# An attention and expert kernel: the score matmuls' second product on 64 rows of high keys, two key chunks side by side

### What does this kernel compute?

```python
q_r = jnp.einsum('bshq,hqr->bhsr', q_big, W_qr)      # R = 64
k_r = jnp.einsum('bld,hdr->bhlr', kv_r, W_kr)
scores = jnp.einsum('bhsr,bhlr->bhsl', q_r, k_r)
attn = jax.nn.softmax(scores, axis=-1)
ctx_c = jnp.einsum('bhsl,bld->bhsd', attn, kv_r)
ctx_lat = jnp.einsum('bhsd,hkd->bhsk', ctx_c, w_kc_kv)
```

### What was edited?

For heads 2 to 15 of each batch the low query part is multiplied with the high keys alone, on 64 rows instead of 128; the product of low queries and low keys falls away there. The matmuls of two chunks are written together: two of 128 rows with the high queries, then two of 64 rows with the low queries, one on each half of the rows, into two banks. For that the high keys of a head's odd chunks are placed on the other half of the rows than those of the even chunks. The first two heads keep 128 rows. A pair waits for the exponentials of both its chunks' previous contents. The written orders of TensorE, VectorE, ScalarE and GpSimd are changed in several places; no other work is added or taken away.

```diff
                 high, low = (f32(t[:, 0:width]) for t in new_keys)
+                upper, lower = (slice(R, P), slice(0, R)) if i == 0 else (slice(0, R), slice(R, P))
                 sp.wait_ge(kr_lo, n * 2 + (i + 5))
-                sp.dma_start(a[0:R], high[0:R]).then_inc(a_placed, 16)
-                sp.dma_start(a[R:P], low[0:R]).then_inc(a_placed, 16)
-                sp.dma_start(b[R:P], high[R:P]).then_inc(b_placed, 16)
-                sp.dma_start(b[0:R], low[R:P]).then_inc(b_placed, 16)
+                sp.dma_start(a[lower], high[0:R]).then_inc(a_placed, 16)
+                sp.dma_start(a[upper], low[0:R]).then_inc(a_placed, 16)
+                sp.dma_start(b[upper], high[R:P]).then_inc(b_placed, 16)
+                sp.dma_start(b[lower], low[R:P]).then_inc(b_placed, 16)
...
-            def scores(at, t, c):
-                lo, width, _ = CHUNKS[c]
-                if t == 0 and c == 0:
+            def scores(at, t, half):
+                chunks = (2 * half, 2 * half + 1)
+                if t == 0 and half == 0:
...
-                    pe.wait_ge(exp_done, at.n * 16 + (4 * t + c - 3))
+                    pe.wait_ge(exp_done, at.n * 16 + (4 * t + chunks[1] - 3))
                 q = [w[:, t * P:(t + 1) * P] for w in qc[at.p]]
-                k = kr[at.two][at.p][:, lo:lo + width]
-                nc.tensor.matmul(score_bank[:, c, 0:width], q[0], k, start=True, stop=False)
-                nc.tensor.matmul(score_bank[:, c, 0:width], q[1], k, start=False, stop=True).then_inc(scores_ready, 1)
+                for c in chunks:
+                    lo, width, _ = CHUNKS[c]
+                    nc.tensor.matmul(score_bank[:, c, 0:width], q[0], kr[at.two][at.p][:, lo:lo + width], start=True, stop=False)
+                for c in chunks:
+                    lo, width, _ = CHUNKS[c]
+                    side = (c + at.p) % 2
+                    rows = slice(0, P) if at.h < 2 else slice(side * R, (side + 1) * R)
+                    nc.tensor.matmul(score_bank[:, c, 0:width], q[1][rows], kr[at.two][at.p][rows, lo:lo + width],
+                                     start=False, stop=True).then_inc(scores_ready, 1)
...
                 score(2, 0)
                 turned(1, 0)
-                score(2, 1)
+                turned(1, 1)
                 if after:
                     chain_b(n + 1, 1)
-                score(2, 2)
-                turned(1, 1)
+                score(2, 1)
                 turned(1, 2)
-                score(2, 3)
...
```

More of the change, by code:

```diff
@@ L364, in head @@
                     rotary_low(n + 1)
-                if at.has(2):
-                    keys_low(n + 2, at.p)
                 if at.has(-1):
@@ L373, in head @@
                     rope_low(n + 1, 0)
+                if at.has(2):
+                    keys_low(n + 2, at.p)
+                if at.has(1):
                     rope_low(n + 1, 1)
@@ L535, in head, with score @@
                 here, before, after, later = at.has(0), at.has(-1), at.has(1), at.has(2)
-                def score(t, c):
+                def score(t, half):
                     if here:
-                        scores(at, t, c)
+                        scores(at, t, half)
                 def turned(t, g):
@@ L551, in head @@
                     keys_between(at, 0)
-                score(0, 1)
                 turned_before(0)
                 turned_before(1)
-                score(0, 2)
+                score(0, 1)
                 if before:
                     context(n - 1, 0, 2)
-                score(0, 3)
                 turned_before(2)
@@ L568, in head @@
                 score(1, 0)
-                score(1, 1)
                 turned(0, 0)
@@ L573, in head @@
                 turned(0, 1)
-                score(1, 2)
-                score(1, 3)
+                score(1, 1)
                 if before:
@@ L603, in head @@
                     context(n, 0, 0, at.h == 0)
+                turned(2, 0)
                 score(3, 0)
@@ L608, in head @@
                 score(3, 1)
-                turned(2, 0)
                 turned(2, 1)
-                score(3, 2)
                 if here:
@@ L615, in head @@
                 turned(2, 3)
-                score(3, 3)
                 if after:
@@ L747, in exps @@
                                                  accum_out=sums[:, at.p, t, c:c + 1]).then_inc(exp_done, 1)
+                if after:
+                    rotary_weights_hi(n + 1)
                 if later:
@@ L752, in head @@
                 turned_before(1)
+                turned_before(2)
                 if before:
                     context_hi(n - 1, 0)
-                turned_before(2)
                 turned_before(3)
@@ L762, in head @@
                     hi(qk[0][:], item_bank[:]).then_inc(qa_hi, 1)
-                if after:
-                    rotary_weights_hi(n + 1)
                 turned(0, 0)
@@ L776, in head @@
                 turned(0, 2)
-                if later:
-                    key_weights_hi(n + 2, at.p)
                 turned(0, 3)
@@ L782, in head @@
                 turned(1, 0)
+                if later:
+                    key_weights_hi(n + 2, at.p)
                 turned(1, 1)
                 turned(1, 2)
-                if later:
-                    query_weights_hi(n + 2)
+                turned(1, 3)
                 if before:
                     context_hi(n - 1, 1)
-                turned(1, 3)
                 if after:
@@ L793, in head @@
                 exps(2)
+                turned(2, 0)
+                if later:
+                    keys_hi(at, 1)
                 if after:
                     chain_hi(n + 1, 2)
-                turned(2, 0)
                 turned(2, 1)
+                turned(2, 2)
                 if later:
-                    keys_hi(at, 1)
-                turned(2, 2)
+                    query_weights_hi(n + 2)
                 turned(2, 3)
@@ L998, in head @@
                 maximum(0, 0)
+                maximum(0, 1)
                 if later:
@@ L1002, in head @@
                 turned_before(1)
-                maximum(0, 1)
                 maximum(0, 2)
@@ L1025, in head @@
                     low(qk[1][:], item_bank[:], qk[0][:]).then_inc(qa_lo, 1)
-                maximum(1, 2)
                 turned(0, 0)
                 turned(0, 1)
+                maximum(1, 2)
                 maximum(1, 3)
-                if before:
-                    reciprocal(n - 1, 1 - at.p)
                 shift(1)
@@ L1034, in head @@
                 turned(0, 3)
+                if before:
+                    reciprocal(n - 1, 1 - at.p)
                 if after:
@@ L1043, in head @@
                 turned(1, 1)
+                turned(1, 2)
                 maximum(2, 2)
-                turned(1, 2)
+                turned(1, 3)
                 maximum(2, 3)
-                turned(1, 3)
                 if before:
@@ L1050, in head @@
                 shift(2)
-                if after:
-                    chain_rope(n + 1, 2)
                 if before:
@@ L1056, in head @@
                     add_output(n - 1, 1 - at.p, 0, at.h == 1)
+                if after:
+                    chain_rope(n + 1, 2)
+                if before:
                     add_output(n - 1, 1 - at.p, 1, at.h == 1)
+                turned(2, 0)
                 maximum(3, 0)
-                turned(2, 0)
-                turned(2, 1)
+                maximum(3, 1)
                 if later:
                     keys_lo(at, 1)
-                maximum(3, 1)
+                turned(2, 1)
+                turned(2, 2)
                 maximum(3, 2)
                 maximum(3, 3)
-                turned(2, 2)
+                shift(3)
                 turned(2, 3)
-                shift(3)
                 if after:
```

### Where does the old version spend its time?

The page is one execution under the profiler, slowest core; times in us unless marked ns, Lnnn a source line. Parts: engine busy times, 40 slices in busy tenths (PEclk is TensorE's granted clock), DMA queues, the critical chain, the costliest instruction groups (busy, mean ns, idle before and its releaser), DMA issues. The chain is left out here.

```text
span 2683.1 us, 45555 instructions
## 1 busy us (share of the span) xinstructions
PE 2397.2 (89%) x14696; PEld 2147.0 (80%) x14696; DVE 1998.5 (74%) x3984; ACT 1624.2 (61%) x4177; POOL 912.5 (34%) x742
## 2 busy tenths in 40 slices
PE   5999999988999999879999999799999997459754
PEld 4899899966999999858999998679999996448643
DVE  5888888877888888768888888778888886354322
ACT  3666676646777767647767767467677765323321
POOL 1333333312344433114433333133333331433222
PEclk8999999998999999979999999899999999569868
DMA  3222222122222222122222221222222215335443
GB/s 124 65 65 65 65 65 65 47 82 64 65 56 55 55 57 58 60 65 55 55 57 60 55 61 45 79 55 56 60 56 58 55 48 217 108 116 189 128 130 121
DMA packets 113791, 204.08 MB, mean 76 GB/s; under 512 B 15572, under 2 KB 58968, under 8 KB 111512
## 3 DMA queue, kind: packets, MB, share of 16 engines
q1 hardware_dynamic: 107304, 178.34, 22.7%
q0 software_dynamic: 5680, 18.62, 2.4%
q10 hardware_dynamic: 576, 4.19, 0.4%
HBM read 123.96 MB, written 31.20 MB: 58 GB/s over the span
## 5 line engine op out<-in xcount | busy, mean ns | idle before, releaser
L673 ACT ACTIVATE eT_hi<-turn_bank 128x512 fp32r<-128x512 f32 (+1 forms) x1024 | 485.0, 513 | 307.0 <-PE turn_bank L483 303.6
L864 DVE TENSOR_TENSOR eT_lo<-turn_bank,eT_hi 128x512 fp32r<-128x512 f32 (+1 forms) x1024 | 570.2, 583 | 121.3 <-ACT eT_hi L673 118.6
L983 DVE TENSOR_REDUCE mx<-score_bank 128x1 f32<-128x402 f32 (+1 forms) x1024 | 554.0, 566 | 100.0 <-PE score_bank L468 99.4
L745 ACT ACTIVATE e<-score_bank,nmax 128x402 f32<-128x402 f32 (+1 forms) x1024 | 591.2, 594 | 11.6 <-DVE nmax L988 11.6
L483 PE MATMUL turn_bank<-ident,e 128*128 128x128 f32 (+1 forms) x3328 | 465.4, 273 | 14.6 <-DVE eT_lo L864 13.5
L467 PE MATMUL score_bank<-kr,qc_hi 128*128 128x402 f32 (+1 forms) x1024 | 402.4, 393 | 31.1 <-ACT e L745 11.1
L483 PEld LDWEIGHTS turn_bank<-ident,e 128*128 128x128 f32 (+1 forms) x3328 | 389.0, 140 | 46.4 <-issue 11.0
L335 POOL TENSOR_TENSOR wr_lo<-wr_in,wr_hi 128x768 fp32r<-128x768 f32 x64 | 118.2, 1847 | 841.5 <-ACT wr_hi L673 841.5
L468 PE MATMUL score_bank<-kr,qc_lo 128*128 128x402 f32 (+1 forms) x1024 | 356.2, 348 | 0.0
L355 POOL TENSOR_TENSOR straight<-straight,turned_q 128x512 f32<-128x512 f32 x180 | 230.3, 1293 | 216.4 <-DVE turned_q L874 216.4
L335 POOL TENSOR_TENSOR qr_lo<-straight,qr_hi 128x512 fp32r<-128x512 f32 x188 | 241.2, 1298 | 68.2 <-ACT qr_hi L673 66.7
(11 more groups left out here) (207 smaller groups left out, 4246.3 us busy)
## 6 DMA issues: line engine op xcount, KB each, us to landing
wr_in<-in_w_first SPq DMA_DIRECT2D x64, 384.0 KB, 3.5
kr<-new_keys_hi SPq DMA_DIRECT2D x168, 100.5 KB, 2.2
kr<-new_keys_lo SPq DMA_DIRECT2D x168, 100.5 KB, 2.2
wq_in<-in_w_first SPq DMA_DIRECT2D x64, 256.0 KB, 2.7
wo_in<-wo_scratch SPq DMA_DIRECT2D x48, 256.0 KB, 2.7
h_scratch<-h SPq DMA_DIRECT2D x39, 256.0 KB, 2.0
early_ew<-in_expert_w SPq DMA_DIRECT2D x8, 1024.0 KB, 16.9
kr<-new_keys_hi SPq DMA_DIRECT2D x56, 99.0 KB, 2.2
```

The source lines that it names most:

```text
L673: return nc.scalar.activation(out, in_, ACT.Copy)
L745: nc.scalar.activation(e32[:, lo:lo + width], score_bank[:, c, 0:width], ACT.Exp, bias=nmax[:, at.p, t:t + 1], accum_out=sums[:, at.p, t, ...
L864: return nc.vector.tensor_tensor(out, full, f32(high), ALU.subtract)
L983: nc.vector.tensor_reduce(mx[:, c:c + 1], score_bank[:, c, 0:CHUNKS[c][2]], AX.X, ALU.max).then_inc(max_part, 1)
```

### How fast was the old version?

| what | value |
| --- | --- |
| time, median of 3 | 2677.79 us (2677.63 to 2683.24) |
| profiled execution: its own time, its span | 2684.79 us, 2683.1 us |
| granted TensorE clock, mean of the span | 0.937 |
| busy: TensorE (PE) / its weight loads / VectorE (DVE) / ScalarE (ACT) / GpSimd (POOL) | 2397.2 / 2147.0 / 1998.5 / 1624.2 / 912.5 us |

### What was expected?

The prediction took TensorE to bound the attention: 67 us saved by overlapping low matmuls, less 16 us for later waits, about 51 us off net, 2627 us. It predicted 2625 us, between 2592 and 2662, with 0.87 for faster.

### Faster or slower?

Run time went up by 4.3%.

The kernel after takes 2794.81 us (median of 4 runs, 2791.57 to 2798.11) against 2679.1 us for the kernel before beside it: a ratio of 1.0429, with a 95% interval from 1.0411 to 1.0447. It is 116 us slower where 51 us less were forecast.

The account below looks back on a forecast made before the run.

Parts of the forecast that it names:

- TensorE bounds the attention: In the attention, TensorE is busy 526 of 550 us, so time taken from its stream comes off nearly whole.
- Two matmuls of 64 rows on different halves run together: In each of 448 pairs of chunks, three score-matmul steps replace four, saving 0.18 us each, 81 us at most.
- Only 0.03 us a pair comes off for the second matmul's own load and start: In each low pair, an estimated deduction for the second's weight load and start, leaving 448 x 0.15 = 67 us.
- The pair's later wait costs 16 us: Before a pair's first matmul, waiting for two exponentials 0.57 us apart costs 4 us a batch, 16 in all.
- Nothing for the new orders as such: In the engines' written orders, the reordering by itself was counted as costing nothing.
- The way to the other side: In the attention, halves don't overlap, a quarter of 256 tiles show the wait, adding 37 us: 2715 us; slower 0.09.

### Why was the prediction wrong?

The main cause: TensorE pays 0.37 to 0.39 us each time it goes from matmuls of 128 rows to matmuls of 64 rows and back, and the change makes it do so 448 times, to save 0.18 us each time. With the low products put back on 128 rows, and all else of the change kept, the kernel took 2714.3 us instead of 2794.8: the 64 rows alone cost 80.5 us. The remaining 33 us are mostly a later start: two chunks' scores are now written as a pair, which waits until the exponentials of both chunks' previous contents are done.

- **TensorE bounds the attention: right.** It is busy for 521 of 550 us after the change (526 before), at the same mean clock over the span, while VectorE falls from 451 to 441 us and ScalarE from 371 to 359 us in such a stretch. What TensorE gained or lost went straight into the time.
- **Two matmuls of 64 rows on different halves run together, which saves 0.18 us a pair, 81 us at most: right.** The second of a pair starts 3 ns after the first (median). With both put on the same half of the rows the kernel took 2878.7 us, 83.9 us more. The Trainium skill says the same in "TensorE: Matmul & The Clock Gate", Part 3: row tiles at different positions start about 4 ns apart.
- **Only 0.03 us a pair comes off for the second matmul's own load and start: wrong, and this is the step that failed.** The prediction priced the second matmul against the first, from no row, and put the border between the two kinds at nothing. In the traces of before, the weights of the next matmul load while the last one runs, so a matmul costs its 0.18 us. At the border that stops. From the last high matmul to the first low one it is 272 ns instead of 184 (medians), 88 too many. From the low pair to the next matmul of 128 rows it is 376 ns instead of 184, 192 too many, and one further step is longer by 56 ns where transposes follow (232 of the 448 times) and by about 105 ns elsewhere. Together that is 0.36 us on average. With high and low matmuls alternating, so that there are twice the passages and as little overlap as with both low matmuls on one half, the kernel took 3053.0 us against 2878.7: 174.3 / 448 = 0.389 us for each further passage. So the term was not a gain of 448 x 0.15 = 67 us but a loss: 448 x (0.36 - 0.18) = 81 us by the steps, 80.5 us by the measured times.
- The Trainium skill, "TensorEngine Tiling (Array Packing)", Key Properties, states that changing the tiling mode, and not just the tile, drains TensorE. The runs agree: 0.37 to 0.39 us for one way there and back, and 3 ns between two matmuls on different halves of the rows.
- **The pair's later wait costs 16 us: right in kind, half its size.** TensorE's waits for exponentials ahead of scores rose from 11.1 to 37.1 us (60 to 2250 us). On 128 rows, with each chunk waiting for its own bank alone in the changed orders, the kernel took 1.0017 times the time before (1.0007 to 1.0026), and with the pair's wait 1.0128 (1.0111 to 1.0145): 1.1%, or 30 us. The 16 us were a guess of 4 us a batch, where the wait now shows about once a head (66 times in 64 heads).
- **Nothing for the new orders as such: nearly right.** In the form on 128 rows with each chunk's own wait and all new orders kept, 0.17%, about 5 us, is left for them.
- **The way to the other side named the wrong mechanism.** It had the halves not run together and a later wait, 2715 us. The halves do run together, and the kernel is still slower than that. Its 37 us for the later wait were near the 30 us measured.

The sum that the runs give, by the ratios: 0.17% for the orders, 1.1% for the pair's wait, 3.0% for the passages net of the overlap, together the 4.29% measured. Each part is the difference of two measured ratios, so that they add up says nothing more; what speaks for the causes is that the steps in the traces (81 us) and the waits (26 us more than before) have these sizes.

Still open is how much is to be had by making fewer passages. With the low matmuls of all four chunks of a tile written together, and VectorE's maxima moved to fit, the kernel took 2751.6 us: each against the kernel before beside it, 48 us less than with pairs, but 34 us over the form without any matmul of 64 rows. The count of passages would have these two level. About 16 of the 34 us are a new wait of TensorE for VectorE's rotary product ahead of the last tile's key products; what makes up the other 18 us was not found.

### What carries over to other kernels?

Where small matmuls are to run side by side on parts of the rows, count the borders with matmuls of another row count as well as the steps saved: here a border there and back cost two score matmuls of 402 columns, so a block of 64 rows has to save more than two of these steps to pay. And before pairing two pieces of work, look at what each waits for: a pair starts when the later one may, and it starved the bounding engine about once a head here. When one engine's work is moved later, look in the other engines' written orders for what stands behind it.

### What did the runs show of the hardware?

What I had not expected: matmuls of 64 rows on the two halves overlap fully (3 ns apart, 0.187 us gained a pair), and yet a change of the row count costs 0.37 to 0.39 us there and back. Within a block of 64 rows the next pair costs only its own step: four low matmuls took 0.57 us, two 0.38 us. The matmuls of 65 rows at the end of each context product stand among those of 128 rows in both kernels, and they show no such border: the step to one is 117 ns and the step to the transpose or score matmul behind it 120 ns in the kernel before (medians), where the others of 256 columns stand 118 ns apart.
